# Moving independent matmuls, a mask and the stores in the last third of a two-layer attention and expert kernel

## The diff under test

In the last stage, TensorE's shared down products (`down1` with `first=True`) and the first pair's gate and up products stand ahead of the transposed split weights' use; the spreading products follow when those are copied, and the bias products stand behind them. The split's transposes use bank 4 in place of 7. VectorE gates the shared expert before it splits the weights. In the second attention the mask is added by GpSimd, after its powers of the same round. `combine` goes over the choices outside and the two tiles inside, with one wait for each choice. The output leaves in two transfers of four tiles in place of eight of one.

```diff
-            for t in range(XT):
-                sp.wait_ge(out_ready, t + 1)
-                sp.dma_start(out.rearrange("b (t p) d -> p (b t) d", p=P)[:, t, :], h_tok[:, t, :]) \
+            for half in range(NHALF):
+                tiles = slice(4 * half, 4 * half + 4)
+                sp.wait_ge(out_ready, 4 * half + 4)
+                sp.dma_start(out.rearrange("b (t p) d -> p (b t) d", p=P)[:, tiles, :], h_tok[:, tiles, :]) \
                     .then_inc(out_stored, 16)
...
+            def add_mask(b):
+                for c in range(2):
+                    pool.wait_ge(s2_relu, 2 * b + c + 1)
+                    scaled = lg[b % 2][:, 2 * c:2 * c + 2, :]
+                    g.tensor_tensor(scaled, scaled, ff0T[:, 2 * c:2 * c + 2, :], ALU.add).then_inc(s2_masked, 1)
+
             for r in range(NB + 3):
                 if 0 <= r - 1 < NB:
                     ln_pow(1, r - 1)
                 if r >= 3:
                     ln_pow(2, r - 3)
+                if 0 <= r - 2 < NB:
+                    add_mask(r - 2)
...
+            def weigh_rows(half, spread):
+                return t.matmul(PS[:, 4 + half, :], spread, splitT[:, half * 512:(half + 1) * 512],
+                                start=True, stop=True)
+
-            def up1(v, v0, w_gate, w_up, rows, spread=None):
+            def up1(v, v0, w_gate, w_up, rows, spread=None, counted=True):
...
                 if spread is not None:
-                    last = t.matmul(PS[:, 4 + half, :], spread, splitT[:, half * 512:(half + 1) * 512],
-                                    start=True, stop=True)
-                last.then_inc(f_filled, 1)
+                    last = weigh_rows(half, spread)
+                if counted:
+                    last.then_inc(f_filled, 1)
...
+            for half in range(2):
+                down1(half, half, w_shd1[:, :], I2, first=True)
             pe.wait_ge(split_ready, 2)
-            split_ps = PS[:, 7, :].bitcast(bf16)
+            pe.wait_ge(wT_ready, 1)
+            split_ps = PS[:, 4, :].bitcast(bf16)
...
             last.then_inc(wT_filled, 1)
+
+
+            pe.wait_ge(f_slot[0], 48)
+            for half in range(2):
+                up1(2 + half, half, f_w[0][:, 0, :, :].rearrange("d e i -> d (e i)"),
+                    f_w[0][:, 1, :, :].rearrange("d e i -> d (e i)"), P, counted=False)
             pe.wait_ge(wT_ready, 3)
             for half in range(2):
-                down1(half, half, w_shd1[:, :], I2, first=True)
+                weigh_rows(half, pair_sel[:, 0, :]).then_inc(f_filled, 1)
             for half in range(2):
                 for q in range(4):
                     t.matmul(PS[:, 6 + half, q * D:(q + 1) * D], wT[:, (4 * half + q) * P:(4 * half + q + 1) * P],
...
-            unit(0, 0, 0, False)
-            unit(0, 0, 1, True)
+            down1(2, 0, f_wd[0], P)
             for r in range(1, 4):
...
-                for i in range(QT * b, QT * (b + 1)):
-                    for k in range(K0):
-                        link(v_.scalar_tensor_tensor(x_tok[:, i, :], yg[:, i, k, :], gate[:, i, k:k + 1],
-                                                     x_tok[:, i, :], ALU.mult, ALU.add))
+                for k in range(K0):
+                    for i in range(QT * b, QT * (b + 1)):
+                        last = v_.scalar_tensor_tensor(x_tok[:, i, :], yg[:, i, k, :], gate[:, i, k:k + 1],
+                                                       x_tok[:, i, :], ALU.mult, ALU.add)
+                    link(last)
...
-                if 0 <= b < NB:
-                    for c in range(2):
-                        dve.wait_ge(s2_relu, 2 * b + c + 1)
-                        scaled = lg[b % 2][:, 2 * c:2 * c + 2, :]
-                        v_.tensor_tensor(scaled, scaled, ff0T[:, 2 * c:2 * c + 2, :], ALU.add) \
-                            .then_inc(s2_masked, 1)
...
-            dve.wait_ge(split_ready, 1)
-
-            link(v_.tensor_copy(split[:, :, 0, :], w_tok[:, :, 0:E2]))
...
             for half in range(2):
                 gated(half, half, I2, vec[0:I2, 9:10], weighted=False)
+            dve.wait_ge(split_ready, 1)
+            link(v_.tensor_copy(split[:, :, 0, :], w_tok[:, :, 0:E2]))
...
```

More of the change, by code:

```diff
@@ L437, in _ @@
                     load_pair(j0 + 4 + r, r)
-            for t in range(XT):
-                sp.wait_ge(out_ready, t + 1)
-                sp.dma_start(out.rearrange("b (t p) d -> p (b t) d", p=P)[:, t, :], h_tok[:, t, :]) \
+            for half in range(NHALF):
+                tiles = slice(4 * half, 4 * half + 4)
+                sp.wait_ge(out_ready, 4 * half + 4)
+                sp.dma_start(out.rearrange("b (t p) d -> p (b t) d", p=P)[:, tiles, :], h_tok[:, tiles, :]) \
                     .then_inc(out_stored, 16)
-            sp.wait_ge(out_stored, 16 * XT)
+            sp.wait_ge(out_stored, 16 * NHALF)
         @block.gpsimd
@@ L1434, in _ @@
             act.wait_ge(wT_filled, 3)
-            s_.activation(splitT[:, :], PS[:, 7, :].bitcast(bf16)[0:96, 0:XT * P], ACT.Copy).then_inc(wT_ready, 1)
+            s_.activation(splitT[:, :], PS[:, 4, :].bitcast(bf16)[0:96, 0:XT * P], ACT.Copy).then_inc(wT_ready, 1)
             with act.Fori(0, PR) as j:
@@ L1981, in _ @@
                 gated(half, half, I2, vec[0:I2, 9:10], weighted=False)
+            dve.wait_ge(split_ready, 1)
+            link(v_.tensor_copy(split[:, :, 0, :], w_tok[:, :, 0:E2]))
+            link(v_.tensor_tensor(resid[:, :, :], w_tok[:, :, 0:E2], split[:, :, 0, :], ALU.subtract))
+            link(v_.tensor_copy(split[:, :, 1, :], resid[:, :, :]))
+            link(v_.tensor_tensor(resid[:, :, :], resid[:, :, :], split[:, :, 1, :], ALU.subtract))
+            v_.tensor_copy(split[:, :, 2, :], resid[:, :, :]).then_inc(split_ready, 1)
             with dve.Fori(0, PR) as j:
```

## What the kernel has to compute

```python
x = x + L0_xattn(ctx, layernorm(x))       # 16 heads, softmax
x = x + L0_ffn(layernorm(x))              # shared expert + top 4 of 32 experts, gates by softmax
x = x + L1_xattn(layernorm(x), ctx, ctx)  # as the kernel computes it, per batch:
#   q = relu(x Wq + bq);  s = relu(q k^T / sqrt(128)) + mask;  x += relu(s v)
x = x + L1_ffn(layernorm(x))
#   w = sigmoid(x Wr + br); keep the 8 largest of 32, normalized
#   shared = (silu(x Wg_s + bg_s) * (x Wu_s + bu_s)) Wd_s + bd_s
#   routed = sum_e w_e * ((silu(x Wg_e + bg_e) * (x Wu_e + bu_e)) Wd_e + bd_e)
```

## Baseline

| | |
|---|---|
| median of 3 runs | 729.49 us (728.83 to 731.23) |
| profiled execution | 730.61 us, span 728.9 us |
| TensorE busy over the span | 660.5 us (91%) |
| VectorE, ScalarE, GpSimd busy | 488.0, 340.3, 415.6 us |

### Its profile

The page is one execution under the profiler, slowest core; times in us unless marked ns, Lnnn a source line. Parts: engine busy times, 40 slices in busy tenths (PEclk is TensorE's granted clock), DMA queues, the critical chain, the costliest instruction groups (busy, mean ns, idle before and its releaser), DMA issues.

```text
span 728.9 us, 13598 instructions
## 1 busy us (share of the span) xinstructions
PE 660.5 (91%) x4887; PEld 469.7 (64%) x4887; DVE 488.0 (67%) x1003; ACT 340.3 (47%) x704; POOL 415.6 (57%) x422
## 2 busy tenths in 40 slices
PE   3699998999999999999999998878997566999996
PEld 2576666677676676766776765538996454655654
DVE  3579888767798767897767886635553776155444
ACT  1466575656565745766655655223341133122221
POOL 5587887758777779887779785465664120000000
PEclk9899999999999999999999999988999598799999
DMA  9940000000000000000000000535852200011100
GB/s 261 284 136 1 1 1 1 2 1 2 1 2 1 5 9 9 9 5 1 4 8 8 3 5 2 167 105 150 232 162 82 78 0 1 0 33 38 39 22 29
DMA packets 55640, 34.67 MB, mean 48 GB/s; under 512 B 13865, under 2 KB 53289, under 8 KB 55450
## 3 DMA queue, kind: packets, MB, share of 16 engines
q1 hardware_dynamic: 51322, 30.42, 14.8%
q0 software_dynamic: 2304, 2.43, 1.1%
q10 hardware_dynamic: 1952, 0.99, 0.6%
HBM read 26.00 MB, written 10.26 MB: 50 GB/s over the span
## 4 chain that ended last, share of the span: by engine, by line
PE 72%; DVE 16%; issue 4%; POOL 4%; DMA 2%; ACT 1%; ACTq 1%; POOLq 0%; DVEq 0%; SPq 0%
PE PS L811 10%; PE PS L798 9%; PE PS L731 6%; PE PS L744 6%; PE PS L1135 5%; PE PS L754 4%; PE PS L1020 4%; PE PS L767 4%; PE PS L1122 4%; PE PS L1125 4%; DVE part_max L1549 3%; PE PS L792 3%; PE PS L820 2%; PE PS L854 2%; PE PS L1030 2%
## 5 line engine op out<-in xcount | busy, mean ns | idle before, releaser
L1549 DVE TENSOR_REDUCE part_max<-PS 128x2 f32<-128x768 f32 x128 | 122.0, 954 | 46.1 <-PE PS L767 45.5
L538 POOL TENSOR_TENSOR p_sum<-p_sum,pT_all 128x512 f32<-128x512 f32 x94 | 120.1, 1277 | 36.0 <-ACT pT_all L1292 32.6
L524 POOL TENSOR_TENSOR rk<-ssm,neg_half 128x8 f32<-128x8 f32 x64 | 112.4, 1756 | 5.3
L1292 ACT ACTIVATE pT_all<-PS,mask_bias 128x512 f32<-128x512 f32 x128 | 85.2, 691 | 55.4 <-PE PS L798 55.4
L798 PE MATMUL PS<-qT,kT 64*128 64x256 f32 x768 | 99.5, 379 | 0.0
L811 PE MATMUL PS<-pT_all,v_cur 128*64 128x256 f32 x768 | 93.5, 383 | 0.0
L798 PEld LDWEIGHTS PS<-qT,kT 64*128 64x128 f32 x768 | 74.4, 190 | 9.5
L731 PE MATMUL PS<-w_qkv,actT 128*128 128x128 f32 x512 | 69.3, 280 | 1.7 <-DVE actT L1505 1.7
L811 PEld LDWEIGHTS PS<-pT_all,v_cur 128*64 128x64 f32 x768 | 49.6, 137 | 24.3 <-issue 5.7
L731 PEld LDWEIGHTS PS<-w_qkv,actT 128*128 128x128 f32 x512 | 63.9, 196 | 2.0 <-issue 2.0
L1970 DVE SCALAR_TENSOR_TENSOR w_qkv<-PS,vec,w_qkv 128x512 f32<-128x512 f32 (+1 forms) x34 | 25.4, 750 | 56.9 <-ACT w_qkv L1427 56.9
(11 more groups left out here) (258 smaller groups left out, 1202.3 us busy)
## 6 DMA issues: line engine op xcount, KB each, us to landing
slots_in<-zero_row SPq DMA_DIRECT2D x1, 2720.0 KB, 11.9
actT<-slots_in SPq DMA_DIRECT2D x32, 68.0 KB, 2.4
y_rows<-zero_row SPq DMA_DIRECT2D x1, 2048.0 KB, 18.9
w_g<-in_L_ffn_wg SPq DMA_DIRECT2D x16, 128.0 KB, 2.5
w_u<-in_L_ffn_wu SPq DMA_DIRECT2D x16, 128.0 KB, 2.8
oT<-in_L_ffn_wg SPq DMA_DIRECT2D x16, 128.0 KB, 2.5
oT<-in_L_ffn_wu SPq DMA_DIRECT2D x16, 128.0 KB, 2.9
ctxT<-in_L_ffn_wd SPq DMA_DIRECT2D x16, 128.0 KB, 2.7
```

The lines of the kernel that those rows point to most:

```text
L524: g.tensor_tensor(rk[:, part], ssm[:, part], neg_half[:, 0:8], ALU.pow).then_inc(rk_done, 1)
L538: g.tensor_tensor(p_sum[n % 2][:, :, :], first[:, :, :], pT[c][:, :, :], ALU.add) \
L1292: s_.activation(pT[c][:, :, :], src, ACT.Exp, bias=mask_bias[:, tile_c:tile_c + 1]) \
L1549: v_.tensor_reduce(part_max[:, i // 2, i % 2, :], PS[:, bank:bank + 2, 0:NKEY // 2], AX.X, ALU.max) \
```

## Forecast, written ahead of the run

The last 170 us were taken as bound by the second attention's waits, mostly through VectorE, then by TensorE's wait for the split and its 1.2 GHz clock. Terms +0.3 - 4 - 0.4, about -4 us: 725.4 us, range 722.3 to 728.4.

## Timing with the edit

Run time went down by 0.85%.

The kernel after takes 723.75 us (median of 4 runs, 722.45 to 724.07); the kernel before, run beside it, took 729.97 us (median of 4). The ratio is 0.9915, 95% interval 0.9900 to 0.9931: 6.2 us faster.

The account below looks back on a forecast made before the run.

Parts of the forecast that it names:

- The last stage: Router's logits to last addition: TensorE no longer waits for the routing weights' split; 3.2 to 6.6 us earlier, 4 taken.
- The mechanism: Last stage: shared products start near 617.3 once VectorE gated them; bias products (3.6 us) move beside silu and gating.
- a choice between two clocks: Last stage: 3.2 us earlier if the clock falls near 620, up to 6.6 if TensorE keeps 2.4 GHz; 4 taken.
- One reading: Last stage before: all TensorE products from 619.82 to the first expert's down product at 633.48 have 1.2 GHz durations.
- The mask on GpSimd: Second attention: two additions take 2.55 us in place of 1.28; the last batch's weighting starts about 0.7 us later.
- The step that failed: Second attention, early batches: the slower mask hides, as GpSimd is idle and VectorE goes on with the next sum.
- The sums over choices: Second attention: two tiles in turn save 0.3 to 0.4 us on the first batch, where they are on the chain.
- The second attention in all: Four-batch pipeline, mask's delay and sums' saving together: near +0.3 us.
- The two stores: Kernel's end: two stores for eight (3.68 us of issue) save perhaps 0.4 us; the second must await the last addition.

## Afterwards

### Why the prediction was right in the sum and wrong in two of its terms

The forecast was 725.4 us with a range of 722.3 to 728.4, and the kernel took 723.75 us: 6.2 us faster where about 4 were forecast. Of the 6.6 us between the two traces, 0.7 lie ahead of the first sum over choices, where nothing was edited.

The main cause is the new order of the last stage: with that order alone, and all else as before, the kernel took 724.84 us against 730.63 us, 5.8 us less. The other three parts together, without it, gave 731.66 against 729.88 us: nothing, or a small loss.

- **The last stage, forecast -4 us, measured -5.3** (from the router's logits to the last residual addition, 116.72 us before and 111.46 after). The mechanism was right. The shared expert's down products no longer wait for the split of the routing weights, nor the first pair's products for ScalarE's copy of it, and the bias products stand beside ScalarE's and VectorE's work. The size was set by a choice between two clocks: 3.2 us if TensorE fell to 1.2 GHz near 620 us as before, 6.6 if it kept 2.4 GHz; 4 was taken. It kept it. The granted clock from 616 to 623 us went from 0.78 to 1.00, the shared down products from 3.67 to 2.05 us, and the first expert's down product came 7.1 us earlier after the logits. How much of this is the clock was shown by putting 13 unused products into TensorE's waits and leaving the old order: 726.51 against 730.63 us, and 3.1 us less in this stage. By that run and an estimate for the first pair, about two thirds of the 7.1 us are the clock's. One reading was off: not all products up to the first expert's down product ran at 1.2 GHz before, as the first pair's second half was back at 2.4 GHz (gate products of 1.02 us at 630.53 us).
- **What was given back.** The prediction had no term for a later fall. In the trace after, the granted clock from 623 to 630 us is 0.76, and the second pair's gate products take 1.91 us in place of 1.02. With the mask back on VectorE, and the last stage the same, it is 1.00 there and the stage 1.66 us shorter. So 7.1 became 5.3. That this lies near the 4 forecast is luck in part: the gain was the larger of the two sizes, and the fall behind it was not foreseen.
- **The mask on GpSimd, forecast +0.7 us for the last batch and hidden before it.** The last batch's delay was sized well: the step from its neighbour's residual addition to its own takes 7.18 us with GpSimd's mask and 6.31 with VectorE's, 0.87 more. The step that failed is that the mask hides in all batches before the last. The third batch loses nearly as much, 7.19 us against 6.38: the last sum over choices stands in the second batch's round, so VectorE has no further sum to go on with there, and the trace before has the third batch's mask on the chain of waits (593.81 us) like the last one's. Nor did VectorE go on freely beside GpSimd: its two normalizations took 2.50 us beside GpSimd's two additions, in place of 0.60, and the transposes ahead of the weighting wait for them. In the last batch GpSimd's additions end 2.41 us after the normalizations' start and the weighting starts 2.83 us after it, where it was 1.85 before; so by an estimate some 0.6 us of the delay are the slower additions and some 0.3 the stopped normalizations. With the mask back on VectorE, the normalizations took 0.60 us, the time from the first sum over choices to the router's logits was 42.54 us in place of 43.72, and the kernel took 720.27 us.
- **The sums over choices, forecast -0.3 to -0.4 us on the first batch.** Eight additions take 2.56 us in place of 3.06 (two behind one wait 0.62, where each behind its own took 0.36 and its wait): 0.5 on the first batch. With the mask on VectorE the last batch's sum is on the chain too, and the time from the first sum to the logits is 1.1 us shorter than before. In the kernel after, a second weighting of 3.26 us, in part at 1.2 GHz, sets that step, and this saving doesn't show.
- **The second attention in all, forecast +0.3 us, measured +0.08** (43.72 us against 43.64 from the first sum to the logits). That the two agree is luck too: the mask cost more, the sums saved more, and the clock had a part that was not forecast. The first batch's weighting ran at 2.4 GHz (2.05 us in place of 3.31) and the second's in part at 1.2 (3.26 in place of 2.05). With the same mask and sums but the last stage as before, the one trace there is has 46.73 us for this stretch.
- **The two stores, forecast -0.4 us, measured -0.75.** From the last addition to the end it is 2.67 us in place of 3.43. Before, the eight issues stand behind one another on SyncE's queue, about 0.43 us each, and the last starts 1.34 us after the last addition (726.81 us against 725.47). After, the second of two starts with that addition (719.66 against 719.63) and takes 0.38 us. The larger transfers take longer from issue to landing, 2.3 us against 1.6, which gives some of it back.

The Trainium skill, in "SBUF — State Buffer", section "Who interferes with whom", says that VectorE and GpSimd share one pair of SBUF ports as an exclusive lock, that `tensor_scalar` can enter a mode that takes it, and that an instruction with two SBUF inputs contends with a GpSimd instruction that reads SBUF; the other "fully blocks". The durations agree, though no run here shows the ports themselves: a normalization took 1.25 us beside an addition of 1.25 us, against 0.30 alone, and eight sums beside two additions 4.55 us against 2.56.

### What to carry to other kernels

Where TensorE waits in a chain of small steps, look at the granted clock of the products behind the wait: work that can stand in the wait is worth its own time and also the time that the products behind it lose at 1.2 GHz, here by an estimate 2.25 and 4.84 of the 7.09 us up to the first expert's down product. Before a piece of VectorE's work goes to GpSimd, look which VectorE instructions will run beside it, and whether VectorE has other work in that place, and not only whether GpSimd is idle: here one addition of 1.25 us stopped a normalization of 0.30 us for its whole length. A change of several parts is worth running in parts: without GpSimd's mask this one takes 720.27 us in place of 723.75, of which the traces put 1.2 us to the second attention, 1.7 to a fall of the clock that it escaped, and the rest to a part that the two kernels have alike; one of its four executions took 723.99 us, so these are the sizes of one trace each.

### What the runs showed of the hardware that was not expected

The clock fell without a longer wait in front of it. In the old order with 13 unused products in TensorE's waits, no gap of TensorE from 614 to 623 us is longer than 0.26 us, and still the first pair's products ran at 1.2 GHz from about 623.2 us, behind products over 64 and over 33 rows (619.24 to 623.17). In the kernel before, the same products and a part of the first pair, one behind another from 619.82 on, stayed at 1.2 GHz until about 630.3. What of these products matters to the clock was not tried.

The clock differs between kernels whose instructions in a stage are the same. The stage from logits to last add took 111.46, 111.32 and 109.80 us in three kernels with one order (the kernel after, the kernel with the last stage's order alone, and the kernel after with the mask back on VectorE), and each reached the first expert's down product 17.64 us after the logits; the 1.5 to 1.7 us are the clock's fall behind it, which the third didn't have. Of four executions of the third kernel, three took 720.1 to 720.4 us with a mean granted clock of 0.973, and one 723.99 with 0.967. Ten executions of the kernel with the mask, the sums and the stores alone, and the last stage as before, spread over 5.7 us. To read a difference of a microsecond between two such kernels, one needs the clock of each stage beside it.
